# New instruction orders, keys and values from 128 shared numbers, patch gathers on ScalarE, doubled small buffers and products of zeros at the start

### Which function is being tuned?

```python
tok = patches @ W + b                      # 36 patches of 768 numbers per image
h = layernorm(concat([cls, tok]) + pos) * gamma + beta
h = concat([h, txt])                       # 114 x 256

x = layernorm(h)
k_eff = (W_dq.T @ W_uq.T @ W_uk)           # 256 x 128, by heads
v_eff = W_uv.T @ W_o.T                     # 128 x 256, by heads
c_kv = x @ W_dkv.T                         # 114 x 128
q = x @ W_dq.T @ W_uq.T
q_lat = einsum('bqhd,hdl->bhql', q, k_eff)
attn = softmax(causal(einsum('bhql,bkl->bhqk', q_lat, c_kv) / sqrt(16)))
h = h + einsum('bhql,hld->bqhd', attn @ c_kv, v_eff)

x = act_quant(layernorm(h))                # 8 bits, one scale per row
y = silu(x @ ternary(w_gate).T) * (x @ ternary(w_up).T)
h = h + act_quant(y) @ ternary(w_down).T
```

### What was edited?

- Keys and values are made in two steps: the rows' 128 shared numbers (`latT`), and from these, with the folded weights `kv_eff` (128 x 512), keys and values. `w_qkv` becomes `w_q` for the queries alone; the two products that folded `W_dkv` into it go, and a transpose of `W_dkv` comes.
- The patches of three images are copied together by ScalarE instead of GpSimd.
- Small buffers (`embn`, `nmax`, `nmax_p`, `rsum`, `y`, `f_*`, `fx`, `fq`) exist twice, and waits guard their reuse two images later.
- The order of every engine is a new list, first steps, loop and last steps each written out. In the loop body of pair i stand feed-forward steps of pairs i - 2 and i - 1.
- The first loads are in a new order; the feed-forward weights have a semaphore each, the loads of text and of tokens two or three.
- TensorE begins with 11 products of a zeroed tile, and then makes the first patch products.
- The hidden rows are transposed in two halves.

```diff
+        w_q = sb("w_q", [P, EK, E])
+        dkvT = sb("dkvT", [P, EK, LAT])
+        warm = sb("warm", [P, 512], BF16)
+        latT = sb("latT", [P, 2 * T])
-        y = sb("y", [P, E])
+        y = sb("y", [P, 2, E])
...
# SyncE: order of the first loads
-            sp.dma_start(query[:], w_query).then_inc(ld_query, 16)
+            sp.dma_start(w_emb[:], tok_w.rearrange("(k p) e -> p k e", p=P)).then_inc(ld_emb, 16)
             load_patches(0, ld_pat[0])
-            sp.dma_start(w_emb[:], tok_w.rearrange("(k p) e -> p k e", p=P)).then_inc(ld_emb, 16)
             sp.dma_start(rows[0:FULL], tok_rows[0:FULL]).then_inc(ld_row, 16)
             sp.dma_start(rows[FULL:ROWS], tok_rows[FULL:ROWS]).then_inc(ld_row, 16)
+            sp.dma_start(query[:], w_query).then_inc(ld_query, 16)
             sp.dma_start(attn[:], w_attn).then_inc(ld_attn, 16)
...
# ScalarE
+            def gather_patches(t):
+                first, x = tile_images(t)[0] // 2, (t - WHOLE) % 2
+                act.wait_ge(ld_pat[2 + (t - WHOLE) // 2], GROUP * 16)
+                act.copy(pat3[:, t - WHOLE].rearrange("p k (m r) -> p m k r", m=GROUP),
+                         pat[:, first:first + GROUP, :, x * B_AT:x * B_AT + IMG]).then_inc(s_pat, 1)
+            def evac_lat(i):
+                act.wait_ge(s_lat_ps, i + 1)
...
+                act.copy(latT[:], M0[:, 0:2 * T]).then_inc(s_lat, 1)
...
# TensorE: steps
+            def warm_up():
+                pe.wait_ge(set_warm, 1)
+                for _ in range(11):
+                    pe.matmul(S_ps[:, 0], warm[:, 0:P], warm[:], start=True, stop=True)
...
-            def project(bank, s, done):
+            def project_lat(i):
...
+                for k in range(EK):
+                    mm = pe.matmul(M0[:, 0:2 * T], dkvT[:, k], xnT[:, k], start=k == 0, stop=k == EK - 1)
+                mm.then_inc(s_lat_ps, 1)
...
             def project_k(i):
-                pe.wait_ge(s_q, i + 1)
-                project(M1, 1, s_k_ps)
...
+                pe.wait_ge(s_lat, i + 1)
+                for f in range(HALVES):
+                    mm = pe.matmul(M1[:, f * 2 * T:(f + 1) * 2 * T], kv_eff[:, f * P:(f + 1) * P], latT[:],
+                                   start=True, stop=True)
+                mm.then_inc(s_k_ps, 1)
...
             def project_v(i):
...
                 for x in range(2):
-                    for k in range(EK):
-                        mm = pe.matmul(M0[0:T, x * E:(x + 1) * E], xnT[:, k, x * T:(x + 1) * T],
-                                       w_qkv[:, k, 2 * E:3 * E], start=k == 0, stop=k == EK - 1)
+                    mm = pe.matmul(M0[0:T, x * E:(x + 1) * E], latT[:, x * T:(x + 1) * T], kv_eff[:, E:2 * E],
+                                   start=True, stop=True)
...
# TensorE: first steps
+            warm_up()
             embed(0)
...
+            fold_query(0)
+            embed_bias()
+            pe.wait_ge(wq_sb, 1)
+            embed(1)
+            copy_const()
+            fold_query(1)
+            transpose_xn(0)
+            pe.wait_ge(s_embn, 2)
+            turn_dkv()
...
+            fold_kv()
...
+            project_lat(0)
+            project_q(0)
...
+            project_k(0)
+            scores(0, 0)
...
# TensorE: the loop (waits left out)
+            with pe.Fori(2, PAIRS - 1) as i:
...
+                gate(i - 2, 1, 0)
+                scores(i, 0)
...
+                up(i - 2, 1, 0)
+                values(i - 1, 1, 1)
...
+                gate(i - 2, 1, 1)
...
+                project_v(i)
+                scores_T(i, 0)
...
+                transpose_max(i, 0)
...
+                up(i - 2, 1, 1)
+                add_max(i, 0)
...
+                transpose_hid(i - 2, 0, 0)
...
+                transpose_hid(i - 2, 0, 1)
...
+                transpose_y(i - 1, 1)
+                values(i, 0, 0)
+                scores(i, 1)
...
+                down(i - 2, 0)
+                values(i, 0, 1)
+                transpose_hid(i - 2, 1, 0)
...
+                transpose_hid(i - 2, 1, 1)
...
+                transpose_xn(i + 1)
...
+                transpose_y(i, 0)
...
+                transpose_fx(i - 1, 0)
+                down(i - 2, 1)
...
+                gate(i - 1, 0, 0)
...
+                transpose_max(i, 1)
+                scores_T(i, 1)
+                add_max(i, 1)
...
+                up(i - 1, 0, 0)
...
+                gate(i - 1, 0, 1)
...
+                project_q(i + 1)
+                project_lat(i + 1)
...
+                up(i - 1, 0, 1)
...
+                transpose_fx(i - 1, 1)
...
+                project_k(i + 1)
+                values(i, 1, 0)
...
```

More of the change, by code:

```diff
@@ L466, in _ @@
[L466 to L479, removed]
+            embed_root(0)
+            ln1_root(0)
+            embed_root(1)
@@ new lines, in _ @@
+            split_max(0, 0)
+            ln1_root(1)
+            embed_root(2)
+            split_max(0, 1)
+            embed_root(3)
+            residual(0, 0)
+            ln2_root(0, 0)
+            embed_root(4)
+            split_max(1, 0)
+            ln1_root(2)
+            embed_root(5)
+            with pool.Fori(2, PAIRS - 1) as i:
+                input_scales(i - 2, 0)
+                residual(i - 2, 1)
+                split_max(i - 1, 1)
+                ln2_root(i - 2, 1)
+                residual(i - 1, 0)
+                input_scales(i - 2, 1)
+                split_max(i, 0)
+                output_scale(i - 2, 0)
+                ln1_root(i + 1)
+                ln2_root(i - 1, 0)
+                output_scale(i - 2, 1)
@@ new lines, in _ @@
+            input_scales(5, 0)
+            residual(5, 1)
+            split_max(6, 1)
+            ln2_root(5, 1)
+            input_scales(5, 1)
+            residual(6, 0)
+            split_max(7, 0)
+            ln2_root(6, 0)
+            residual(6, 1)
+            ln2_root(6, 1)
+            split_max(7, 1)
+            input_scales(6, 0)
+            output_scale(5, 0)
+            output_scale(5, 1)
+            residual(7, 0)
+            input_scales(6, 1)
+            ln2_root(7, 0)
@@ L481, in _ @@
+            output_scale(6, 0)
+            output_scale(6, 1)
+            residual(7, 1)
+            ln2_root(7, 1)
+            input_scales(7, 0)
+            input_scales(7, 1)
+            output_scale(7, 0)
+            output_scale(7, 1)
         @block.scalar
@@ new lines, in _ @@
+            gather_patches(3)
+            evac_max(0, 0)
+            exp(0, 0, 0)
+            evac_v(0)
+            exp(0, 0, 1)
+            gather_patches(4)
+            sum_abs(1, wu_f, wu)
+            evac_yT(0, 0)
+            evac_xnT(1)
+            evac_lat(1)
+            round_weights(0, wg_f)
+            evac_max(0, 1)
+            evac_k(1)
+            gather_patches(5)
+            exp(0, 1, 0)
+            exp(0, 1, 1)
+            evac_q(1)
+            round_weights(1, wu_f)
@@ new lines, in _ @@
+            round_weights(2, wd_f)
+            evac_yT(0, 1)
+            evac_max(1, 0)
+            evac_v(1)
+            exp(1, 0, 0)
+            exp(1, 0, 1)
+            evac_yT(1, 0)
+            with act.Fori(2, PAIRS - 1) as i:
+                evac_xnT(i)
+                evac_fxT(i - 2, 0)
+                tanh(i - 2, 0, 0)
+                evac_max(i - 1, 1)
+                exp(i - 1, 1, 0)
+                tanh(i - 2, 0, 1)
+                exp(i - 1, 1, 1)
+                evac_q(i)
+                evac_lat(i)
+                evac_fxT(i - 2, 1)
+                evac_k(i)
+                tanh(i - 2, 1, 0)
+                evac_yT(i - 1, 1)
+                tanh(i - 2, 1, 1)
+                evac_v(i)
+                quant(i - 2, 0)
+                evac_max(i, 0)
+                exp(i, 0, 0)
+                exp(i, 0, 1)
+                evac_hT(i - 2, 0)
+                quant(i - 2, 1)
+                evac_yT(i, 0)
+                evac_hT(i - 2, 1)
@@ new lines, in _ @@
+            evac_fxT(5, 0)
+            evac_xnT(7)
+            tanh(5, 0, 0)
+            evac_max(6, 1)
+            exp(6, 1, 0)
+            tanh(5, 0, 1)
+            exp(6, 1, 1)
+            evac_q(7)
+            evac_lat(7)
+            evac_fxT(5, 1)
+            evac_k(7)
+            tanh(5, 1, 0)
+            evac_yT(6, 1)
+            tanh(5, 1, 1)
+            evac_max(7, 0)
+            quant(5, 0)
+            exp(7, 0, 0)
+            exp(7, 0, 1)
+            evac_v(7)
+            evac_hT(5, 0)
@@ new lines, in _ @@
+            quant(5, 1)
+            evac_yT(7, 0)
+            evac_hT(5, 1)
+            evac_fxT(6, 0)
+            tanh(6, 0, 0)
+            evac_max(7, 1)
+            tanh(6, 0, 1)
+            evac_fxT(6, 1)
+            exp(7, 1, 0)
+            tanh(6, 1, 0)
+            exp(7, 1, 1)
+            tanh(6, 1, 1)
+            quant(6, 0)
+            evac_yT(7, 1)
+            evac_hT(6, 0)
+            quant(6, 1)
+            evac_hT(6, 1)
+            evac_fxT(7, 0)
+            tanh(7, 0, 0, S_ps[:, 0])
```

(312 more changed lines are left out.)

985 lines of the change are left out of this document (422 added, 563 removed).

### What did one profiled run look like?

The page is one execution under the profiler, slowest core; times in us unless marked ns, Lnnn a source line. Parts: engine busy times, 40 slices in busy tenths (PEclk is TensorE's granted clock), DMA queues, the critical chain, the costliest instruction groups (busy, mean ns, idle before and its releaser), DMA issues.

```text
span 275.8 us, 7240 instructions
## 1 busy us (share of the span) xinstructions
PE 223.2 (81%) x2795; PEld 165.8 (60%) x2795; DVE 187.3 (68%) x411; ACT 137.9 (50%) x198; POOL 70.8 (26%) x211
## 2 busy tenths in 40 slices
PE   3396784598966999899989989998999899877625
PEld 3164562485744868486767657684776777554415
DVE  0132389614877587877896787878769977777871
ACT  2113743441352275657565664846575566556541
POOL 3011025402441322232323142232323221231300
PEclk9999998769999799999999999999999999999977
DMA  7996610000000010000000000000000000000001
GB/s 222 331 380 203 193 35 0 1 2 12 18 7 17 8 29 2 21 19 0 17 0 17 0 17 0 17 0 17 17 0 17 0 17 2 19 17 4 17 0 35
DMA packets 8835, 11.92 MB, mean 43 GB/s; under 512 B 1396, under 2 KB 6804, under 8 KB 8818
## 3 DMA queue, kind: packets, MB, share of 16 engines
q1 hardware_dynamic: 8225, 11.42, 13.0%
q10 hardware_dynamic: 593, 0.26, 0.4%
HBM read 9.36 MB, written 1.87 MB: 41 GB/s over the span
## 4 chain that ended last, share of the span: by engine, by line
PE 53%; DVE 20%; ACT 15%; issue 5%; DMA 3%; POOL 2%; ACTq 1%; DVEq 0%; POOLq 0%
PE M L977 7%; PE S_ps L1038 5%; PE GU_ps L1126 5%; PE GU_ps L1105 5%; PE GU_ps L1133 5%; ACT prob L540 4%; PE M L994 4%; DVE hs L767 4%; ACT th L555 4%; PE GU_ps L960 3%; DMA ident_h<-consts 3%; DVE hid L761 3%; ACT kT L525 3%; PE GU_ps L1119 3%; PE M L960 3%
## 5 line engine op out<-in xcount | busy, mean ns | idle before, releaser
L704 DVE TENSOR_REDUCE nmax<-S_ps 114x8 f32<-114x912 f32 x32 | 33.9, 1100 | 7.5 <-PE S_ps L1029 7.5
L977 PE MATMUL M<-xnT,w_qkv 128*128 128x228 f32 x120 | 30.6, 405 | 3.0 <-ACT xnT L514 3.0
L555 ACT ACTIVATE th<-GU_ps,xs 114x512 f32<-114x512 f32 x29 | 19.9, 687 | 21.1 <-PE GU_ps L1105 21.1
L977 PEld LDWEIGHTS M<-xnT,w_qkv 128*128 128x128 f32 x120 | 25.2, 217 | 6.1 <-ACT xnT L514 3.4
L540 ACT ACTIVATE prob<-S_ps 114x912 f32<-114x912 f32 x32 | 27.9, 928 | 1.2 <-PE S_ps L1054 1.2
L404 POOL TENSOR_TENSOR h<-h,y 114x256 f32 (+1 forms) x16 | 11.6, 727 | 60.7 <-DVE y L712 60.7
L755 DVE SCALAR_TENSOR_TENSOR ga<-th,GU_ps 114x512 f32<-114x512 f32 x29 | 19.9, 685 | 5.0 <-ACT th L555 4.9
L559 ACT ACTIVATE hq<-hid,hs 114x1024 f32<-114x1024 f32 x16 | 18.4, 1150 | 9.6 <-DVE hs L777 8.9
L1068 PE MATMUL M<-prob,vone 114*32 114x114 f32 x512 | 17.5, 266 | 6.9 <-ACT prob L540 6.3
L761 DVE TENSOR_TENSOR hid<-ga,GU_ps 114x512 f32<-114x512 f32 x29 | 19.9, 688 | 4.3 <-PE GU_ps L1119 2.6
L563 ACT ACTIVATE hT<-GU_ps 128x912 bf16<-128x912 f32 x15 | 14.0, 930 | 14.3 <-PE GU_ps L1126 14.3
(11 more groups left out here) (156 smaller groups left out, 446.4 us busy)
## 6 DMA issues: line engine op xcount, KB each, us to landing
pat<-patches SPq DMA_DIRECT2D x8, 303.0 KB, 8.6
out<-res SPq DMA_DIRECT2D x16, 112.0 KB
h<-txt SPq DMA_DIRECT2D x1, 1078.0 KB
wg_f<-w_gateT SPq DMA_DIRECT2D x1, 1024.0 KB, 11.0
wu_f<-w_upT SPq DMA_DIRECT2D x1, 1024.0 KB, 13.0
wd_f<-w_downT SPq DMA_DIRECT2D x1, 1024.0 KB, 15.4
w_emb<-tok_w SPq DMA_DIRECT2D x1, 768.0 KB, 7.2
attn<-w_attn SPq DMA_DIRECT2D x1, 640.0 KB, 9.1
```

What stands on the lines that cost most here:

```text
L555: act.activation(th[0:T, x, n], banks[n][0][0:T], ACT.Tanh, scale=xs[0:T, x, 2:3]).then_inc(s_th, 1)
L704: dve.tensor_reduce(nmax[0:T, p * 2 * HPB:(p + 1) * 2 * HPB].rearrange("p (j c) -> p j c", j=2), S_ps[0:T, p * 2:p * 2 + 2, 0:HPB * T].rea ...
L977: mm = pe.matmul(bank[:, f * 2 * T:(f + 1) * 2 * T], w_qkv[:, k, s * E + f * P:s * E + (f + 1) * P], xnT[:, k], start=k == 0, stop=k == EK ...
```

### How long did it take before?

| | before |
|---|---|
| time, median of 3 runs | 279.3 us (278.95 to 281.14) |
| profiled execution: its own time | 277.63 us |
| its span | 275.8 us |
| busy: TensorE / VectorE / ScalarE / GpSimd | 223.2 / 187.3 / 137.9 / 70.8 us |
| mean granted clock of TensorE | 0.962 |
| chain that ended last: TensorE / VectorE / ScalarE | 53% / 20% / 15% of the span |

### Faster or slower?

New time over old: 0.8989, so faster.

| | before | after |
|---|---|---|
| time, median | 279.12 us (278.06 to 281.14, 4 runs) | 251.16 us (249.88 to 251.26, 4 runs) |
| profiled execution: its own time | 277.63 us | 251.18 us |
| its span | 275.8 us | 249.3 us |
| busy: TensorE / VectorE / ScalarE / GpSimd | 223.2 / 187.3 / 137.9 / 70.8 us | 217.3 / 175.8 / 143.0 / 67.7 us |
| idle on TensorE (span less busy) | 52.6 us | 32.0 us |

The ratio is 0.8989 with a 95% interval of 0.8952 to 0.9027: 28.0 us less, 10.1% faster. In the two profiled executions the span falls by 26.5 us: 5.9 us less busy time on TensorE, although 4.82 us of products of zeros are new in it, and 20.7 us less idle time. Executions of one kernel differ by 1 to 2% (those over 1.5% above its fastest count in no ratio), so the lengths between marks of a trace are used beside the times.

What follows compares the result with a forecast made beforehand. TensorE was taken to bound the kernel, busy 30.50 of 33 us in the steady stretch. 12 us from seven pairs and 4 us at the start made 16 us off 279.3: 263 us, range 251 to 277.

Steps and rivals of the forecast that it cites:

- the first two pairs: Pairs 0 and 1, where the pipeline fills: no term of their own, counted at the steady gain of some 1.75 us per pair.
- seven distances between pairs: Loop: some 1.75 us less per pair over seven pairs taken to run at the steady pace, 12 us together.
- The pace of a pair: Steady loop, 25.12 us per pair: 0.87 us less from fewer products and 0.9 us of TensorE's idle time, some 1.75 us.
- The 4 us at the start: Start: first patch products no longer wait behind constants, second patch products move ahead of the first scores; 4 us less.
- The products of zeros: Start, on TensorE: they fill time in which it would wait; no size of their own given.
- The doubled buffers: Loop: with the new order they can take TensorE's 1.9 us idle time per pair; 0.9 us of it counted on.
- The other side: Loop: VectorE waits in its fixed order for TensorE's late work; 1.2 us more per pair, 289 us; slower by over 1%: 0.12.
- The longer tail: After the loop: a longer tail of feed-forward work adds to the slower case of 289 us; no separate size.

### Why was the prediction wrong in size?

The forecast was 16 us off 279.3 (263 us, in a range of 251 to 277); 28.0 us came off, which is the lowest end of that range. The direction and the kind of cause (idle time of TensorE, and fewer products) were right, the sum was not.

- **Main cause: the new order of all engines, which cut TensorE's idle time from 52.6 to 32.0 us.** With the order kept, but the gathers put back on GpSimd, the zeros left out and the keys' products made twice (so that TensorE has the old count of a key projection), the kernel took 255.5 us against 278.9 before: 23.4 of the 28.0 us remain, with 33.9 us of idle time. That run also keeps the new order of loads, the two-step way to keys and values and the hidden rows' transposes in halves; these were not taken apart from the lists. Of the doubled buffers five were shown to bring nothing in the loop.
- **The step that failed: the sum took the first two pairs at the steady pace's gain.** It priced the start and the steady pace, and let that pace hold for seven distances between pairs, the two in which the pipeline fills among them; they had 3.5 us. Between the first row maxima of pair 0 and of pair 2 the kernel before took 75.61 us, of which TensorE was idle 15.5; after, 50.44 us with 4.7 idle. Part of these 25.2 us is feed-forward work put off to the end, where the stretch after pair 7's first maxima grew from 43.76 to 51.87 us. The net, 17.1 us against the 3.5 us forecast, is the largest term: 11.5 us of it are idle time of TensorE. The trace of the kernel before showed the room: from 31.26 to 106.87 us TensorE was busy 60.09 of 75.61 us, against 92.94 of 100.45 us in the loop, and its longest waits there were for token tiles of VectorE and transposed maxima and rows of ScalarE (2.3 to 3.5 us each). The forecast's terms against what came, in the profiled executions: the start 4 and -0.3 us, the first two pairs with the tail 3.5 and 17.1, the five steady paces 8.75 and 9.8.
- **The pace of a pair** was forecast 1.75 us shorter, 0.87 from fewer products and 0.9 from idle time. It became 2.0 us shorter (25.1 to 23.1). Making the keys' products twice brought 0.77 us per pair back, so that term was nearly right; the order took about 1.2 us per pair. TensorE is now busy 90.08 of 92.50 us there. But the steady pace stands for five distances between pairs, not seven: 9.8 us, not 12.
- **The 4 us at the start** came and were lost again. The first scores ended at 27.37 instead of 31.22 us, since the patch products no longer wait behind the constants. But VectorE's list has the bias rows of the later tiles ahead of the first row maxima, and waits 10.62 us for their load, until 31.25 us; the maxima began at 31.59 instead of 31.26 us. The forecast followed TensorE's list and not VectorE's. TensorE lost more by the wait: after standing idle from 27.37 to 31.82 us it made the next products, the first of three images, in 5.21 us, at a granted clock of 0.50. With the loads of the bias rows issued earlier on SyncE, or moved to ScalarE's queue, it went straight from the first scores to these products, and they took 2.84 us; but the times were 254.0 and 253.7 us, as the issue of the loads then held up the gate weights or ScalarE. How much of the 4 us would reach the end stays open.
- **The products of zeros** at the start fill a wait, as forecast: they run from 1.31 to 6.13 us, and the first patches end TensorE's wait at 7.86 us (7.75 without them). The first patch products then took 2.84 us; with the zeros left out 5.44 us, and the same count of products for the second pair 2.83 us. The granted clock of the two stretches, 0.97 and 1.00, does not show the difference. This gain too ends in the wait for the bias rows.
- **The gathers** had no term in the forecast. In the old order they cost 4.2 us: moved to ScalarE alone they brought the kernel from 278.9 to 274.7 us, because two steps of VectorE had run 3.12 and 3.15 us beside the copies of GpSimd and then ran 0.73 and 0.49. In the Trainium skill, "SBUF — State Buffer", section "Who interferes with whom", the ports that VectorE and GpSimd share are a lock held for a whole instruction, and the second to come is blocked; the trace agrees in kind, as the slowed steps end 0.2 to 0.3 us after the copies, though at the second place one instruction of VectorE, of 3.15 us, outlasted two copies of 1.5 us each and did not come in between them. In the new order, with the zeros left out and the keys' products made twice, the first two copies on GpSimd stretched two instructions from 0.99 to 3.72 us, and the later two stretched others to 1.49 and 2.24 us. Each time VectorE then went on to wait over 5 us for a load, for which it waited longer with the copies on ScalarE (10.62 and 6.05 us), and pairs 0 and 1 took 50.24 us in place of 50.44: nothing of it was left.
- **The doubled buffers** were named with the order as what takes the idle time. With five waits of the loop tightened as for single buffers, the pace was 23.2 us and the time 250.8 us: these five are not needed in the loop. The rest of them, and the first and last steps, were not tried.
- **The other side**, VectorE as the new limit, did not come: it is busy 77.69 of 92.50 us in the loop. The longer tail that was named with it did come, with 8.1 us. Some 3 us of these go with the granted clock: with the five waits of the loop tightened, and the same last steps, the profiled execution took 48.67 us from pair 7's first maxima to the end, at 0.96, in place of 51.87 at 0.83, and the same 386 instructions kept TensorE busy 34.24 us in place of 38.05 (one execution of each).

### What carries over to other kernels?

Before pricing a steady loop, cut the whole run at marks of the work and count the bounding engine's idle time in each stretch: here the 75.61 us in which the pipeline fills held 15.5 us of it, more than the 125.17 us of the steady pace (9.4 us) that the forecast was made from. Follow each change on every engine's list, as a step that one engine no longer waits for may wait in another engine's list behind something unrelated. The value of a part depends on the order around it: the same gathers cost 4.2 us in one order, and in another they stretched VectorE's steps just as much ahead of waits for loads, and nothing of it was left.

### What did the runs show of the hardware?

- The issue of a load can hold its engine for long: 11.09 us for three loads of 74 KB in SyncE's queue of the kernel after, behind twelve loads whose issues took 0.36 to 0.56 us each, and 13.77 us for one load of 20 KB on ScalarE, which began nothing else until 19.62 us. The kernel after, in the order of time:

```profile
6.80 11.09 SPq L344 DMA_DIRECT2D rows<-tok_rows  x3
17.93 3.07 SPq L345 DMA_DIRECT2D rows<-tok_rows  x1
...
31.82 5.21 PE L1168 MATMUL GU_ps<-w_emb,pat 128*111 128x256 f32 x12 [4.45 <-DVE rows L751]
```

- After 4.45 us of waiting, TensorE made (last line above) the first triple tile's products in 5.21 us in the kernel after; from 30 to 36 us the granted clock was 0.50, the lower of its two levels (1.2 GHz). With the zeros left out, the gathers on GpSimd and the keys' products made twice, they took 2.81 us after a wait of 1.17 us, and the granted clock of the whole stretch of pairs 0 and 1 was 1.00.
